# A two-layer graph network: aggregate in channel rows, features kept in PSUM, attention output inside the edge stage

## The diff under test

The attention work goes one node tile in every 5 steps, and its output `Y1` is made inside the edge stage too, in 8 later steps, with the residual added by VectorE. The stage has 125 steps in place of 126. The aggregate is mapped by matmuls of 64 x 64 that leave channels in the partitions, two node ranges stacked. ScalarE squares it out of PSUM and prepares the linear terms, GpSimd sums the squares of the three vector components, and VectorE evaluates the polynomial by operations with a scalar per partition. The features stay in PSUM for the statistics; ScalarE applies the norm on the way out. The router's weights are dot products on VectorE, transposed between the matmuls of the feed-forward.

```diff
-NQ = ROUNDS * QR
-NO = NQ // 2
+NQ = ET // 4
+NO = -(-NQ // 2)
+MT1 = 5
+Y1AT = [MT1 * NT + 12 + 4 * i for i in range(8)]
 # GpSimd, behind the gathers
+            for q in range(2):
+                pool.wait_ge(S["s_are"], 6 * q + 5)
+                pool.tensor_tensor(VV[:, q, :], SQA[:, q, 1, :], SQA[:, q, 2, :], ALU.add).then_inc(S["s_bte"], 1)
+                ...
+                pool.tensor_tensor(VV[:, q, :], VV[:, q, :], SQA[:, q, 3, :], ALU.add).then_inc(S["s_bte"], 1)
 # ScalarE, mix1
-                t, f = divmod(n, 7)
+                t, f = divmod(n, MT1)
-                if t < NT and f == 1:
+                if t < NT and f == 0:
                     ...
                     act.activation(K1[t % 2], ps[:, 6, :], ACT.Copy)
                     squares(0).then_inc(S["s_k1q"], 1)
-                if t < NT and f == 3:
+                if t < NT and f == 1:
                     act.wait_ge(S["s_v1"], c + 1)
                     squares(1).then_inc(S["s_v1q"], 1)
-                if t < NT and f == 6:
+                if t < NT and f == 4:
 # ScalarE, tail
-            (copies of AR, BT, Y1 and OT out of PSUM)
+            for q in range(2):
+                ...
+                a0 = ps[:, 4 * q, 0:NCH]
+                act.activation(SQA[:, q, 0, :], a0, ACT.Square).then_inc(S["s_are"], 1)
+                act.activation(LIN[:, q, 0, :], a0, ACT.Identity, bias=wc[:, 0:1], scale=wc[:, 1:2]).then_inc(S["s_are"], 1)
+                act.activation(LIN[:, q, 1, :], a0, ACT.Identity, bias=wc[:, 5:6], scale=wc[:, 6:7]).then_inc(S["s_are"], 1)
+                for b in range(1, 4):
+                    act.wait_ge(S["s_ar"], 2 * q + 1 + b // 2)
+                    act.activation(SQA[:, q, b, :], ps[:, 4 * q + b, 0:NCH], ACT.Square).then_inc(S["s_are"], 1)
 # TensorE, mix1
-                if t < NT and f in (0, 2):
+                if t < NT and f in (0, 1):
                     (K or V of a tile; V waits for s_k1q)
-                if 1 <= t <= NT and f == 1:
+                if 1 <= t <= NT and f == 2:
+                if n in Y1AT:
+                    ...
+                    for k in range(2):
+                        mm = pe.matmul(ps[:, 6 + i % 2, :], GM1[:, k, o * P:(o + 1) * P], YT[:, k, 512 * c:512 * c + 512],
+                                       start=(k == 0), stop=(k == 1))
+                    mm.then_inc(S["s_y1"], 1)
 # TensorE, tail
+            for q in range(2):
+                for p in range(2):
+                    for h in range(2):
+                        for r in range(2):
+                            mm = pe.matmul(ps[half(h), 4 * q + 2 * p + r, 0:NCH], wl[half(r), p, half(r)],
+                                           acc1[half(r), p, span_of(h, q)], start=True, stop=True)
+                    mm.then_inc(S["s_ar"], 1)
+            for q in range(2):
+                pe.wait_ge(S["s_b"], q + 1)
+                for k in range(2):
+                    for h in range(2):
+                        pe.matmul(ps[:, 4 * q + 2 * h + k, 0:NCH], bds[:, k, :], YT[:, k, span_of(h, q)], ...)
+                    for r in range(2):
+                        for h in range(2):
+                            mm = pe.matmul(ps[half(r), 4 * q + 2 * h + k, 0:NCH], bdb[half(h), min(2 * k + r, 1), :],
+                                           BC[half(h), 2 * k + r, q * NCH:(q + 1) * NCH], ...)
+                    mm.then_inc(S["s_o"], 1)
-            (router matmuls with wrb, and transposes of WB, ahead of the feed-forward)
             for i in range(32):
+                if i == 4:
+                    ...
+                    pe.wait_ge(S["s_wcol"], 1)
+                    for t in range(NT):
+                        tr = pe.transpose(ps[:, t // 4, t % 4 * P:(t % 4 + 1) * P],
+                                          wcol[:, t:t + 1].broadcast_to([P, P]), ident)
 # VectorE, mix1: the rsqrt steps at f 2 and 3 in place of 4 and 5; then
+                    if n - 1 in Y1AT:
+                        ...
+                        dve.scalar_tensor_tensor(Y1[:, o, 512 * c:512 * c + 512], ps[:, 6 + i % 2, :], boc[:, o:o + 1],
+                                                 XT[:, o, 512 * c:512 * c + 512], ALU.add, ALU.add)
 # VectorE, tail
-            for h in range(2):
-                (24 operations of 128x512 each on AR and BR)
+            for q in range(2):
+                ...
+                dve.scalar_tensor_tensor(u, q0, wc[:, 3:4], u, ALU.mult, ALU.add)
+                link(dve.scalar_tensor_tensor(v, q0, wc[:, 7:8], v, ALU.mult, ALU.add))
+                dve.wait_ge(S["s_bte"], 2 * q + 2)
+                link(dve.scalar_tensor_tensor(v, vv, wc[:, 8:9], v, ALU.mult, ALU.add))
+                dve.scalar_tensor_tensor(u, vv, wc[:, 4:5], u, ALU.mult, ALU.add)
+                for x in range(3):
+                    dve.tensor_tensor(BC[:, 1 + x, nodes], a[1 + x], v, ALU.mult)
+                dve.tensor_tensor(tp, a[0], u, ALU.mult)
+                dve.scalar_tensor_tensor(BC[:, 0, nodes], vv, wc[:, 2:3], tp, ALU.mult, ALU.add).then_inc(S["s_b"], 1)
+            (bn_stats out of PSUM, 500 nodes at a time)
-            (XT = OT * osc + XT, then + obi)
+            (XT = Y1 + OT, where ScalarE has made OT = features * osc + obi out of PSUM)
+            for t in range(NT):
+                dve.wait_ge(lny[3], t + 1)
+                ins = dve.scalar_tensor_tensor(OUTR[:, t, :], YROW[:, t, :], 1.0, wrr, ALU.mult,
+                                               ALU.mult, accum_out=wcol[:, t:t + 1])
```

More of the change, by code:

```diff
@@ L244, in build @@
         shv = r3.take(ETP * 4).rearrange("p (t k) -> p t k", k=4)
[L247 to L252, removed]
+        SQA = arena[:, 8192:8192 + 8 * NCH].rearrange("p (q b n) -> p q b n", q=2, b=4)
+        LIN = arena[:, 23552:23552 + 4 * NCH].rearrange("p (q v n) -> p q v n", q=2, v=2)
+        VV = arena[:, 25600:25600 + 2 * NCH].rearrange("p (q n) -> p q n", q=2)
+        TP = ring[:, 6720:6720 + 2 * NCH].rearrange("p (q n) -> p q n", q=2)
+        BC = arena[:, 26752:26752 + 8 * NCH].rearrange("p (b n) -> p b n", b=4)
+        Y1 = cols(19456)
+        OT = cols(12288)
         HT = cols(12320, 8)
@@ L256, in build @@
         wl = vacc[:, 0:NA * P].rearrange("p (h c) -> p h c", h=NA)
-        bdb = r4.take(256).rearrange("p (k c) -> p k c", k=2)
+        bdb = r4.take(128).rearrange("p (v c) -> p v c", v=2)
         bds = r4.take(256).rearrange("p (k c) -> p k c", k=2)
-        wc = r4.take(9 * 64).rearrange("p (v c) -> p v c", v=9)
+        wc = r4.take(9)
         pat = r4.take(512).rearrange("p (a b c) -> p a b c", a=2, b=2)
-        wrb = r4.take(256).rearrange("p (k c) -> p k c", k=2)
+        wrr = r4.take(D)
         ltm = r4.take(P)
@@ L428, in _ @@
                     for k in range(4):
[L429 to L434, removed]
+                        pool.indirect_dma_start(G1[:, n % NSLOT, k, :], None, utab,
+                                                bass.IndirectOffsetOnAxis(ap=src[:, 4 * n + k:4 * n + k + 1], axis=0)
+                                                ).then_inc(g1l[n % NSLOT], 16)
+            for q in range(2):
+                pool.wait_ge(S["s_are"], 6 * q + 5)
+                pool.tensor_tensor(VV[:, q, :], SQA[:, q, 1, :], SQA[:, q, 2, :], ALU.add).then_inc(S["s_bte"], 1)
+                pool.wait_ge(S["s_are"], 6 * q + 6)
+                pool.wait_ge(S["s_bte"], 2 * q + 1)
+                pool.tensor_tensor(VV[:, q, :], VV[:, q, :], SQA[:, q, 3, :], ALU.add).then_inc(S["s_bte"], 1)
         @block.scalar
@@ L616, in mix1 @@
                     v.then_inc(S["s_v1n"], 1)
-                if n == 7 * NT + 5:
+                if n == MT1 * NT + 6:
                     act.wait_ge(S["s_A1"], j + 1)
@@ L622, in mix1 @@
                     v.then_inc(S["s_Am1"], 1)
-                if n == 7 * NT + 8:
+                if n == MT1 * NT + 9:
                     act.wait_ge(S["s_G1"], j + 1)
@@ L637, in _ @@
                     silu(j, 3 * o + 7, 1)
-                    collect(j, 2 * o + 1, 1)
+                    if 2 * o + 1 < NQ:
+                        collect(j, 2 * o + 1, 1)
                     silu(j, 3 * o + 8, 0)
                     mix1(j, 2 * o + 1)
[L641 to L663, removed]
+            for q in range(2):
+                act.wait_ge(S["s_w4"], 16 * NLOAD["s_w4"])
+                act.wait_ge(S["s_ar"], 2 * q + 1)
+                a0 = ps[:, 4 * q, 0:NCH]
[5 more added lines that the diff above has]
+                    act.activation(SQA[:, q, b, :], ps[:, 4 * q + b, 0:NCH], ACT.Square).then_inc(S["s_are"], 1)
@@ L664, in _ @@
             act.wait_ge(S["s_nvar"], 1)
             act.activation(nrm, nrm, ACT.Sqrt).then_inc(S["s_nstd"], 1)
+            act.wait_ge(S["s_nr"], 2)
+            for c in range(4):
+                h, q = divmod(c, 2)
+                for k in range(2):
+                    act.activation(OT[:, k, c * NCH:(c + 1) * NCH], ps[:, 4 * q + 2 * h + k, 0:NCH], ACT.Identity,
```

(167 more changed lines are left out.)

49 lines of the change are left out of this document (8 added, 41 removed).

## The program it belongs to

```python
# L1 graph part: msg0, msg1 are the per-node sums of the edge messages
A0 = msg0 @ W_lin0;  A1 = einsum('ncx,cd->ndx', msg1, W_lin1)
sc0 = h0 @ Wsc0;     sc1 = einsum('ncx,cd->ndx', h1, Wsc1)
vv = sum(A1 * A1, -1)
B0 = Wc0[:,0]*A0 + Wc0[:,1]*A0*A0 + Wc0[:,2]*vv + Wc0[:,3]*A0**3 + Wc0[:,4]*A0*vv
B1 = (Wc1[:,0] + Wc1[:,1]*A0 + Wc1[:,2]*A0*A0 + Wc1[:,3]*vv)[..., None] * A1
o0 = B0 @ WB0 + sc0; o1 = einsum('ncx,cd->ndx', B1, WB1) + sc1
# o0: batch norm over nodes; o1: divided by its rms over nodes and components
# L1 attention part: K and V normalized per head, out = q @ (K^T V) / n, @ Wout + bout
# L1 feed-forward: w = x @ wr + br; the 999 nodes of largest w get
# (gelu(x @ w1 + b1) @ w2 + b2) * w added
```

## Where the time went without the edit

| what | value |
|---|---|
| median of 3 runs | 1653.01 us (1646.22 to 1653.49) |
| profiled execution, its own time | 1646.3 us |
| its span | 1644.5 us |
| mean granted clock of TensorE | 0.894 |
| TensorE matmul busy | 1313.0 us (80%) |
| VectorE / ScalarE / GpSimd busy | 961.9 / 572.2 / 957.1 us |
| 850 to 1350 us (edge stage): PE / DVE / ACT busy | 434.94 / 354.10 / 200.00 us of 500, clock 0.96 |
| 1425 to 1450 us (tail): PE / DVE / ACT busy | 11.06 / 14.17 / 5.76 us of 25, clock 0.76 |

### Its profile

How to read it: one execution, slowest core, us unless ns; L and a number is a source line. 1 busy time by engine, 2 the same in 40 slices (tenths; PEclk the granted TensorE clock), 3 DMA queues, 4 the chain that set the end, 5 groups by cost and what they waited for, 6 DMA issues and landing times.

```text
span 1644.5 us, 39777 instructions
## 1 busy us (share of the span) xinstructions
PE 1313.0 (80%) x13447; PEld 788.2 (48%) x13447; DVE 961.9 (58%) x2519; ACT 572.2 (35%) x1849; POOL 957.1 (58%) x1008
## 2 busy tenths in 40 slices
PE   3587877878878778585788988888888888865999
PEld 2354545545545545344444444444444445534467
DVE  5445545555443444355676767676767767586753
ACT  3233333333333333134243434343434333333420
POOL 0777777777777777302677777777777777300000
PEclk9678889888798898687899999999999999987999
DMA  6433333333332332032333333333333333200001
GB/s 214 111 74 83 79 79 85 76 80 80 78 83 74 80 85 73 15 143 89 92 111 113 109 113 113 113 112 109 113 108 113 110 110 114 67 0 0 1 13 37
DMA packets 79036, 141.96 MB, mean 86 GB/s; under 512 B 25562, under 2 KB 34170, under 8 KB 78328
## 3 DMA queue, kind: packets, MB, share of 16 engines
q0 software_dynamic: 40128, 81.99, 18.9%
q1 hardware_dynamic: 38712, 57.46, 11.5%
HBM read 134.69 MB, written 4.67 MB: 85 GB/s over the span
## 4 chain that ended last, share of the span: by engine, by line
PE 36%; POOL 18%; DVE 18%; issue 17%; DMA 5%; DVEq 3%; ACT 2%; SPq 0%; POOLq 0%; PEldq 0%; ACTq 0%
POOL ring L420 18%; DVE arena L1381 6%; PE ps L967 4%; PE ps L953 4%; PE ps L940 4%; PE ps L989 4%; DMA ring<-mtab,src 4%; PE ps L1113 3%; PE ps L1104 3%; DVE arena L1379 3%; DVE arena L1371 3%; PE ps L783 2%; PE ps L701 1%; PE ps L976 1%; DVE small L1133 1%
## 5 line engine op out<-in xcount | busy, mean ns | idle before, releaser
L430 POOL DMA_INDIRECT arena<-utab,src x500 | 474.6, 949 | 259.2 <-issue 147.3
L420 POOL DMA_INDIRECT ring<-mtab,src x500 | 480.3, 961 | 196.9 <-issue 188.0
L1243 DVE TENSOR_TENSOR arena<-ps,ring 128x1024 f32<-128x1024 f32 x125 | 153.0, 1224 | 283.7 <-PE ps L783 278.3
L1381 DVE TENSOR_TENSOR arena<-ps,arena 128x768 f32<-128x768 f32 x252 | 228.2, 947 | 0.0
L582 ACT ACTIVATE arena<-ps 128x512 f32<-128x512 f32 x195 | 117.0, 600 | 314.9 <-PE ps L940 309.9
L953 PE MATMUL ps<-arena 64*128 64x256 f32 x1016 | 151.9, 419 | 87.9 <-DVE arena L1381 87.9
L967 PE MATMUL ps<-arena 128*8 128x256 f32 x4032 | 170.5, 313 | 0.0
L783 PE MATMUL ps<-arena,ring 128*64 128x128 f32 x2000 | 162.5, 313 | 0.0
L1371 DVE TENSOR_TENSOR arena<-arena,ps 128x16 f32 x512 | 87.1, 170 | 124.2 <-PE ps L976 66.0
L774 PE MATMUL ps<-ring 128*32 128x97 f32 x1000 | 50.8, 278 | 125.8 <-DMA ring<-mtab,src 125.4
L953 PEld LDWEIGHTS ps<-arena 64*128 64x128 f32 x1016 | 91.6, 193 | 122.1 <-issue 76.7
(11 more groups left out here) (226 smaller groups left out, 1840.5 us busy)
## 6 DMA issues: line engine op xcount, KB each, us to landing
arena<-in_eaT SPq DMA_DIRECT2D x125, 256.0 KB
ring<-mtab,src POOLq DMA_INDIRECT x500
arena<-utab,src POOLq DMA_INDIRECT x500
arena<-in_rbf SPq DMA_DIRECT2D x132, 32.0 KB
ring<-in_fw SPq DMA_DIRECT2D x2, 1024.0 KB, 5.7
utab<-arena SPq DMA_DIRECT2D x4, 512.0 KB, 4.1
XT<-in_xT SPq DMA_DIRECT2D x2, 1000.0 KB
out<-XT SPq DMA_DIRECT2D x15, 128.0 KB, 1.7
```

The lines of the kernel that those rows point to most:

```text
L420: pool.indirect_dma_start(MR[:, n % 4, k, 0:H], None, mtab, bass.IndirectOffsetOnAxis(ap=src[:, 4 * n + k:4 * n + k + 1], axis=0)).then_in ...
L430: pool.indirect_dma_start(G1[:, n % NSLOT, k, :], None, utab, bass.IndirectOffsetOnAxis(ap=src[:, 4 * n + k:4 * n + k + 1], axis=0)).then_ ...
L1243: dve.tensor_tensor(RM[:, n % 2, :, :, :], ps[:, 1, 0:P].rearrange("p (t q) -> p t q", t=4).unsqueeze(3).broadcast_to([P, 4, KH, WIN]), SW ...
L1381: return dve.tensor_tensor(q[:, :, 3 * part - 2:3 * part + 1, :], tp[:, :, part + 1:part + 2, :].broadcast_to([P, 4, 3, H]), x[:, :, 1:4, ...
```

## Measured

Run time went down by 1.5%.

| | before | after |
|---|---|---|
| median | 1649.62 us (4 runs) | 1624.77 us (4 runs, 1624.54 to 1625.80) |
| ratio, 95% interval | | 0.985, 0.982 to 0.9881 |
| span of the profiled execution | 1644.5 us | 1622.8 us |
| edge stage: first gather to first aggregation matmul | 768.20 to 1430.53: 662.3 us | 767.10 to 1452.64: 685.5 us |
| aggregation to the last statistic | 62.7 us | to 1481.51: 28.9 us |

The kernel is 25 us faster by the medians, and its profiled execution is 21.7 us shorter. Two large pieces partly cancel in it. The tail is 43.8 us shorter (33.8 + 2.3 + 7.7). The edge stage is 23.2 us longer. The rest of the difference of the spans, 1.1 us, lies ahead of the stage.

The account below looks back on a forecast made before the run. It took the edge stage, where TensorE and VectorE alternate, and the tail's serial chain as the stretches that change: 1653 - 43 + 23, about 1633, put at 1630 us; range 1606 to 1648.

Parts of the forecast that it names:

- 43 us less in the tail: Serial chain behind the edge stage: 35 us less on the chain, perhaps 2 from the norm on ScalarE, net 6 from the router.
- 23 more in the edge stage: Edge stage: Y1 adds 11 us, waiting adds 16, one step fewer takes off 4; a net loss of 23.
- 3 taken off by judgement: Whole kernel: the sum of about 1633 us put at 1630, since light steps can absorb some of the waiting.
- In it lie the Y1 matmuls, which leave it: Tail's 62.7 us chain of waits: Y1's 14.03 us lie in it, with 42 polynomial operations at 0.70 each and transposes.
- The 28 us of the new chain: New tail chain: aggregation about 4 us, squares, sums and polynomial some 18, exposed features 5, statistics 2; 35 less than before.
- 2 forecast: Tail: applying the norm on ScalarE saves perhaps 2 us.
- 6 forecast: Tail: router's rows, 9.6 us together, leave the path; transposes return and 16 dot products are waited for: net 6 us.
- Y1 inside the edge stage costs 11 us: Edge stage: 8 Y1 blocks of 1.75 us, 14 us, partly into TensorE's slack, cost 11.
- The 4 us of the one step that goes: Edge stage: one of 126 steps goes, which saves 4 us.
- the matmul for V waits for ScalarE's squares of K: Edge stage, denser schedule: V's matmul follows K's by one step; one more microsecond of waiting in each of 16 tiles, 16 us.
- The 4.5 us for a copy and eight squares: ScalarE between K's and V's matmuls: copy 0.60 us plus 8 times 0.252 + 0.239; TensorE has about 3.4 of other work.
- light steps: Edge stage: light steps can absorb some of the waiting, the reason for 1630 us in place of about 1633.

## Afterwards

### Why the prediction was right in its sum and wrong in steps

The forecast was 1630 us: 43 us less in the tail, 23 more in the edge stage, and 3 taken off by judgement. 1624.77 was measured. The traces give 43.8 less and 23.2 more, but several of the causes named behind these sums were not the ones that acted, and that the sums agree so closely is in part luck.

The main cause of the gain is the polynomial of the tail on VectorE, which became short while Y1, the attention's output matmuls beside it, left. From the first aggregation matmul to the last statistic the time fell from 62.7 to 28.9 us. In the kernel before, VectorE's two halves of 24 operations ran 34 us in a row, and the first half of 17.2 us was followed by 19.5 us in which the second half, Y1 and the transposes ran side by side. In the kernel after, the features begin 11.5 us behind the first aggregated block, and nothing stands in place of the 19.5: 25.2 us in all. Two runs show the parts: with 9 operations a half in the kernel before and nothing else changed, the kernel took 1638.75 us against 1648.09, and with Y1 put behind the edge stage of the kernel after it took 1642.49 us, 17.7 more than the change as made. No run took both out of the kernel before. The rest of the 33.8 us is read from the two chains of waits alone: 5.2 us at the aggregation and its way out of PSUM, 4.2 at the statistics, and 0.7 lost at the features.

"In it lie the Y1 matmuls, which leave it", beside 42 polynomial operations on the same chain, was wrong. The chain holds the first half's 21 operations at 0.70 us and 3 more; behind them Y1 stands where the second half ran at the same time. Leaving Y1 out of the kernel before gave 1651.16 against 1648.99 us, no gain. Its move matters only together with the shorter polynomial.

The 28 us of the new chain came out at 28.9 by terms that missed both ways. About 4 was forecast for the aggregation, 18 for the squares, sums and both halves of the polynomial, 5 for the features, of which only the second half was to be exposed, and 2 for the statistics, which add up to 29. The chain shows 1.2, 11.5, 14.5 and 1.7: the second half of the polynomial is what hides, beside the first half's features, and all the feature matmuls are exposed.

From the last statistic to the last transposes ahead of the feed-forward, where ScalarE now applies the norm, the time fell by 2.3 us (2 forecast); from there to the end, where the router's weights left the path, by 7.7 (6 forecast). No run took these apart.

That Y1 inside the edge stage costs 11 us was wrong: with Y1 taken out of the stage the edge steps took 686.4 us against 685.5. Y1 fell into steps that GpSimd's gathers hold at 5.0 us, four at 1.25.

The 4 us of the one step that goes do not show either. Both kernels issue 500 of these gathers. With one tile of K and V work in every 7 steps and Y1 behind the stage, 125 steps took 660.7 us; the 126 of the kernel before took 660.4 to the end of their last matmul (768.20 to 1428.59).

That the matmul for V waits for ScalarE's squares of K, 16 us in all, was wrong in the mechanism. The 4.5 us for a copy and eight squares came from adding up busy times of instructions that overlap: in the trace of the kernel after, the copy begins at 877.72 us and the last read of the accumulator ends at 879.94, 2.2 us in all. The trace shows no idle time of TensorE ahead of the K and V matmuls. And with V still one step behind K, but one tile in every 7 steps, the loss was gone.

The main cause of the longer edge stage is the denser schedule by itself, one node tile of K and V work in every 5 steps in place of 7. With one tile of K and V work in every 7 steps in place of 5, Y1 behind the stage in both, the edge steps took 660.7 us in place of 686.4, and the kernel 1613.84 in place of 1642.49. Spread over 7 steps a tile, as in the kernel before, the work averages out to 5.06 us a step, just above the gathers' 5.0; over 5 it makes 5.56, and the 45 steps that follow cannot make up for it, since their gathers hold them at 5.0. With three gathers in those later steps (a part of the messages left out) they took 4.55 us, and the kernel 1607.94. So the hope that light steps, those without K and V work, absorb some of the waiting, the 3 us taken off, failed as well. The steps 4.1 to 4.3 us apart at the end of the kernel before were no measure of a light step: GpSimd began its last gather at 1410.43 us and the last of these steps began at 1419.69, so they lived on rows gathered ahead, which lie in three buffers. The forecast of 23 us came out by 11 and 16 that were not there, 4 that did not show, and a gather floor that was not in it.

Why a step with K and V work at density 5 takes 5.56 us was not tried: in the run with three gathers the first 80 steps kept four. An estimate from the traces goes most of the way. The steps with three gathers take 4.55 us, of which Y1's 13.9 us over 45 steps are 0.3. A tile's K and V work takes TensorE 5.1 us (busy 53.6 us for 13.5 tiles of K and V and 16.2 for 14 tiles of their product, 850 to 1330 us): 0.7 a step at one tile in 7 and 1.0 at one in 5. 4.2 + 0.7 lies under the gathers' 5.0, 4.2 + 1.0 above it; the other 0.3 or so of the 5.56 stays open.

### What to carry to other kernels

A stage with two engines near their limits has a floor per step. Work spread over all its steps rides on the floor's slack; the same work bunched into some of them raises those and gets nothing back from the others: here 25.7 us of the edge stage between one tile in 5 steps and one in 7. Before a term of a chain is called saved, look at what ran beside it: here 14 us of matmuls were worth nothing until the polynomial next to them was short. A sum that comes out right says little of its terms: 28 us were forecast and 28.9 measured, with features of 14.5 us where 5 were expected. And an instruction's busy time is no interval between instructions: measure a row of them from the first start to the last end.

### What the runs showed of the hardware

- An indirect gather has a price of its own on GpSimd. One of 128 rows held it for 0.94 to 0.96 us, and the next began 0.30 later, with rows of 256 floats as with rows of 64. At 1.25 us each, 500 of them make 625 us.
- Accumulating activations overlap. Eight squares of 128x64 with their reads, 0.25 + 0.24 us busy each, went from 878.20 to 879.94 us, 0.22 a pair.
- VectorE and GpSimd got in each other's way. While GpSimd added (1460.00 to 1461.65 us), an operation of VectorE with both tensors in SBUF, begun at 1460.59, took 1.59 us; the same one in the second half, without GpSimd, took 0.74, and so it did in the first half with the sums on VectorE. The Trainium skill, page "SBUF — State Buffer", section "SBUF: two separate sides", says that the port pair that the two share is an "exclusive lock", held for the whole instruction by whichever starts first, also between a VectorE operation with two SBUF inputs and a GpSimd operation that reads SBUF; the trace agrees with it, with 1.59 against 0.74.
- TensorE came back slow from a pause. In the kernel after it did nothing from 1456.5 to 1465 us, and the next four feature matmul instructions took 3.70 us at a granted clock of 0.50, the 1.2 GHz level; four later ones took 1.87 at 0.98, near 2.4 GHz. The stretches (us; length, busy and count of PE, PEld, DVE, ACT, POOL, then the clock, DMA share, GB/s):

```profile
1456.50:1465.00 8.50, 0.00 (x0) 0.00 (x0) 5.84 (x9) 5.18 (x9) 5.93 (x4) 0.77 0.04 16
1465.30:1469.00 3.70, 3.64 (x6) 1.19 (x6) 3.63 (x7) 0.00 (x0) 0.00 (x0) 0.50 0.00 0
1471.00:1479.00 8.00, 8.00 (x32) 2.72 (x36) 4.00 (x7) 0.00 (x0) 0.00 (x0) 0.98 0.00 0
```
